# Cross-attention in a decoder layer: key chunks added on GpSimd before the ones products, transposes of x placed earlier

**Profile.** One profiled execution on the slowest core, in us unless ns is written; L12 is line 12 of the kernel. 1 busy time (PEld: TensorE's weight loads), 2 busy tenths in 40 slices (PEclk: granted clock), 3 DMA queues, 4 the chain that ended last, 5 costly groups with the idle time before them and its releaser, 6 DMA issues. The chain is left out here.

```text
span 1927.5 us, 40124 instructions
## 1 busy us (share of the span) xinstructions
PE 1788.4 (93%) x14248; PEld 1489.0 (77%) x14248; DVE 1158.9 (60%) x2059; ACT 698.8 (36%) x1450; POOL 468.6 (24%) x552
## 2 busy tenths in 40 slices
PE   3999999999999997689999999999869999999998
PEld 2778888888888875567787777777558989889896
DVE  5576777777777764367777777777644233333323
ACT  6444445544444431434434434443331111111111
POOL 3234444444444331212312222221200000000000
PEclk8899999999999997889999999999879999999999
DMA  4111121111111110735455444544160110101010
GB/s 137 23 32 46 50 57 41 41 42 42 41 41 55 43 43 12 215 84 139 110 126 125 122 122 123 128 114 116 46 215 23 43 44 22 44 22 44 22 44 22
DMA packets 165801, 137.68 MB, mean 71 GB/s; under 512 B 65136, under 2 KB 135792, under 8 KB 165744
## 3 DMA queue, kind: packets, MB, share of 16 engines
q1 hardware_dynamic: 165744, 136.93, 25.8%
HBM read 57.70 MB, written 28.31 MB: 45 GB/s over the span
## 5 line engine op out<-in xcount | busy, mean ns | idle before, releaser
L92 PE MATMUL f_bank<-f_xt_hi,f_w 128*128 128x256 f32 x1024 | 292.3, 285 | 1.8 <-DVE f_xt_lo L2003 1.8
L94 PE MATMUL f_bank<-f_xt_hi,f_w 128*128 128x256 f32 x1024 | 290.2, 283 | 0.0
L93 PE MATMUL f_bank<-f_xt_lo,f_w 128*128 128x256 f32 x1024 | 288.6, 282 | 0.0
L2013 DVE TENSOR_SCALAR f_hq<-f_bank,f_b 128x256 fp8e4<-128x256 f32 x128 | 61.8, 483 | 253.0 <-ACT f_hq L1969 252.3
L1969 ACT ACTIVATE f_hq<-f_bank,f_b 128x256 fp8e4<-128x256 f32 x128 | 60.5, 473 | 402.6 <-PE f_bank L94 402.6
L92 PEld LDWEIGHTS f_bank<-f_xt_hi,f_w 128*128 128x128 f32 x1024 | 193.9, 189 | 3.9 <-issue 2.1
L93 PEld LDWEIGHTS f_bank<-f_xt_lo,f_w 128*128 128x128 f32 x1024 | 194.6, 190 | 0.4
L94 PEld LDWEIGHTS f_bank<-f_xt_hi,f_w 128*128 128x128 f32 x1024 | 192.6, 188 | 0.0
L1645 DVE TENSOR_REDUCE c_mx<-c_bank 128x2 f32<-128x512 f32 x256 | 164.9, 686 | 36.8 <-PE c_bank L1395 36.8
L1560 ACT ACTIVATE c_pt<-c_bank 128x512 f32<-128x512 f32 x256 | 132.2, 615 | 89.6 <-PE c_bank L1412 89.6
L1660 DVE RECIPROCAL c_rec<-c_bank 128x256 f32<-128x256 f32 x64 | 112.5, 1758 | 53.9 <-PE c_bank L1428 52.3
(11 more groups left out here) (225 smaller groups left out, 4514.7 us busy)
## 6 DMA issues: line engine op xcount, KB each, us to landing
c_kst<-c_k_hi SPq DMA_DIRECT2D x128, 128.0 KB, 2.3
c_qst<-c_q_hi SPq DMA_DIRECT2D x128, 128.0 KB, 3.4
d_xt<-in_xt SPq DMA_DIRECT2D x16, 518.0 KB, 4.5
d_xn<-in_x SPq DMA_DIRECT2D x16, 512.0 KB, 3.6
x_scratch<-d_xn SPq DMA_DIRECT2D x16, 512.0 KB, 2.8
c_xr<-x_scratch SPq DMA_DIRECT2D x16, 512.0 KB, 4.7
c_kst<-c_k_lo SPq DMA_DIRECT2D x64, 128.0 KB, 2.3
c_qst<-c_q_lo SPq DMA_DIRECT2D x64, 128.0 KB, 3.2
```

The lines of the kernel that those rows point to most:

```text
L92: pe.matmul(out, lhi, rhi, start=first, stop=False)
L93: pe.matmul(out, lhi, rlo, start=False, stop=False)
L94: return pe.matmul(out, llo, rhi, start=False, stop=last)
L2013: dve.tensor_scalar(hq[:, par, m, :], bank[j % 4][:, L:2 * L], b1[:, m:m + 1], 0.0, ALU.add, ALU.max, saturate=False)\
```

**Timings so far.**

| what | value |
|---|---|
| time, median of 3 | 1929.85 us |
| the profiled execution: its own time, its span | 1929.35 us, 1927.5 us |
| TensorE busy, share of the span | 1788.4 us, 93% |
| VectorE busy | 1158.9 us, 60% |
| ScalarE busy | 698.8 us, 36% |
| GpSimd busy | 468.6 us, 24% |
| 870 to 1290 us (full steps of the cross-attention): TensorE, VectorE, ScalarE, GpSimd busy | 409.0, 314.6, 186.1, 96.7 us of 420 |
| granted TensorE clock in that stretch | 1.00 |
| mean of one there: maximum, reciprocal, its product, x remainder | 685, 1758, 425, 681 ns |

**Computes.**

```python
qh = (q @ Wq + bq).reshape(B, LQ, 16, 32).transpose(0, 2, 1, 3)
kh = (k @ Wk + bk).reshape(B, LKV, 16, 32).transpose(0, 2, 1, 3)
vh = (v @ Wv + bv).reshape(B, LKV, 16, 32).transpose(0, 2, 1, 3)
scores = jnp.einsum('bhqd,bhkd->bhqk', qh, kh) / np.sqrt(32)
attn = jax.nn.softmax(scores, axis=-1)
out = jnp.einsum('bhqk,bhkd->bhqd', attn, vh)
x = layernorm(x + out.transpose(0, 2, 1, 3).reshape(B, LQ, 512) @ Wo + bo)
```

**Patch.** Each group's two key chunks of exponentials are added on GpSimd, and the ones products run on the sum, half as many, one group later than the products with the values. Products and sums of the four groups now have four banks, 4 to 7. The transposes of x for batch b+2 come behind the first four scores instead of behind the last group, with the copy and the remainder of x on ScalarE and VectorE moved forward accordingly, and x is loaded one batch earlier. The context has one buffer instead of two. The last group's sums and its normalization come between the first maxima and the second key projection. The maxima are transposed into bank 2 instead of bank 0, and no longer wait for the query remainders.

```diff
@@ SyncE
             def load(b, par):
-                after(sp, cx_los, b, back=2)
-                sp.dma_start(cx[par][:, :, :], ...)
+                after(sp, cx_los, b, back=1)
+                sp.dma_start(cx[:, :, :], ...)
+
+            def load_x(b, par):
                 after(sp, x_bo, b, back=2)
                 sp.dma_start(xr[par][:, :, :], ...)
...
+                if ahead > 2:
+                    load_x(plus(b, 3), 1 - par)
@@ TensorE
             def project_keys(b, j):
-                after(pe, outs, b, GROUPS - 1 + j, 2)
+                after(pe, outs, b, j + 1, 2)
...
             def project_values(b, c):
-                after(pe, xt_los, b)
+                after(pe, cx_los, b)
+                after(pe, outs, b, c + 3, 2)
+                after(pe, vs, b, back=1)
...
-            def weigh(b, par, g):
+            def weigh(b, par, g, newest):
                 after(pe, exps, b, GH * (g + 1))
                 after(pe, vs, b)
                 if g >= 2:
-                    after(pe, outs, b, g - 1)
+                    after(pe, outs, b, g + 1, 1)
+                    after(pe, xt_los, newest)
                 else:
                     after(pe, y_s, b, 4, 1)
-                for left, lhs in ((0, v[par]), (L, None)):
-                    for c in range(NC):
-                        for j in range(GH):
-                            h = GH * g + j
-                            last = pe.matmul(bank[4 + g % 2][j * DH:(j + 1) * DH, left:left + L],
-                                             ones[:, :] if lhs is None else lhs[:, c, h * DH:(h + 1) * DH],
-                                             pt[:, h % SLOTS, c * L:(c + 1) * L], start=c == 0, stop=c == NC - 1)
+                for c in range(NC):
+                    for j in range(GH):
+                        h = GH * g + j
+                        last = pe.matmul(bank[4 + g][j * DH:(j + 1) * DH, 0:L], v[par][:, c, h * DH:(h + 1) * DH],
+                                         pt[:, h % SLOTS, c * L:(c + 1) * L], start=c == 0, stop=c == NC - 1)
+                last.then_inc(av_mm.sem, 1)
+
+            def weight_sums(b, g):
+                after(pe, boths, b, g + 1)
+                for j in range(GH):
+                    last = pe.matmul(bank[4 + g][j * DH:(j + 1) * DH, L:2 * L], ones[:, :], both[g % 2][:, j, :], start=True, stop=True)
                 last.then_inc(pv_mm.sem, 1)
 
-            def transpose_max(b, newest):
+            def transpose_max(b):
                 after(pe, maxes, b)
-                after(pe, q_los, newest)
                 for c in range(NC):
-                    last = pe.transpose(bank[0][0:H2, c * P:(c + 1) * P], mx[:, c, :], ident[:, :])
+                    last = pe.transpose(bank[2][0:H2, c * P:(c + 1) * P], mx[:, c, :], ident[:, :])
...
                 for h in range(GH):
                     scores(b, par, h, ahead)
+                if ahead > 1:
+                    transpose_x(mb_, par)
                 for g in range(1, GROUPS):
                     for j in range(GH):
                         scores(b, par, g * GH + j, ahead)
-                    weigh(b, par, g - 1)
-                weigh(b, par, GROUPS - 1)
+                    weigh(b, par, g - 1, plus(b, ahead))
+                    if g > 1:
+                        weight_sums(b, g - 2)
+                weigh(b, par, GROUPS - 1, plus(b, ahead))
+                weight_sums(b, GROUPS - 2)
...
-                if ahead > 1:
-                    transpose_x(mb_, par)
                 maxes_of(0)
                 for j in range(2):
                     if ahead > 1:
                         project_keys(mb_, j)
+                    if j == 0:
+                        weight_sums(b, GROUPS - 1)
                 maxes_of(2)
@@ ScalarE
             def exponent(b, h):
                 after(act, st_mm, b, h + 1)
                 g = h // GH
                 if h % GH == 0:
-                    after(act, pv_mm, b, (g - 1) if g >= 2 else GROUPS + g - 1, 0 if g >= 2 else 1)
+                    after(act, av_mm, b, (g - 1) if g >= 2 else GROUPS + g - 1, 0 if g >= 2 else 1)
+                    after(act, boths, b, (g - 1) if g >= 2 else GROUPS + g - 1, 0 if g >= 2 else 1)
...
                     exponent(b, h)
-                    if h == H2 - GH - 1 and ahead > 1:
+                    if h == GH and ahead > 1:
+                        x_high(mb_)
+                    if h == GH + 2 and ahead > 1:
                         context_high(mb_, par)
-                    if h == H2 - 3:
+                    if h == H2 - 1:
                         out_high(b, 0)
                 out_high(b, 1)
                 out_high(b, 2)
                 if ahead > 1:
-                    x_high(mb_)
+                    high(mb_, par, k_mm, 4, bk, k_hi, k_his, kst_in)
                 out_high(b, GROUPS - 1)
@@ VectorE
             def normalize(b, g):
-                bk_ = bank[4 + g % 2]
+                bk_ = bank[4 + g]
                 after(dve, pv_mm, b, g + 1)
...
-                for g in range(GROUPS):
+                if ahead > 1:
+                    x_low(mb_)
+                for g in range(GROUPS - 1):
                     normalize(b, g)
...
                 some(range(0, 2))
-                if ahead > 1:
-                    x_low(mb_)
+                normalize(b, GROUPS - 1)
                 some(range(2, 4))
@@ GpSimd
+            def both_chunks(b, g):
+                after(pool, exps, b, GH * (g + 1))
+                after(pool, pv_mm, b, (g - 1) if g >= 2 else GROUPS + g - 1, 0 if g >= 2 else 1)
+                first = GH * g % SLOTS
+                chunks = pt[:, first:first + GH, :]
+                pool.tensor_tensor(both[g % 2][:, :, :], chunks[:, :, 0:L], chunks[:, :, L:2 * L], ALU.add).then_inc(boths.sem, 1)
...
             def step(b, par, ahead):
+                both_chunks(b, 0)
                 if ahead > 1:
                     context_low(plus(b, 2), par)
+                for g in range(1, GROUPS):
+                    both_chunks(b, g)
                 for g in range(GROUPS):
                     out_low(b, g)
```

More of the change, by code:

```diff
@@ L72, in steps, with far_steps @@
         step((it, 1), 1, 2, True)
+    step((B // 2 - 1, 0), 0, 1, True)
+    step((B // 2 - 1, 1), 1, 0, True)
+def far_steps(eng, step):
+    step((0, 0), 0, 3, False)
+    step((0, 1), 1, 3, True)
+    with eng.Fori(1, B // 2 - 2) as it:
+        step((it, 0), 0, 3, True)
+        step((it, 1), 1, 3, True)
+    step((B // 2 - 2, 0), 0, 3, True)
+    step((B // 2 - 2, 1), 1, 2, True)
     step((B // 2 - 1, 0), 0, 1, True)
@@ L1161, in cross_layer @@
         bv = sb("bv", [P, KT])
-        bv_rows = sb("bv_rows", [P, KT, P])
         bo = sb("bo", [P, D])
         xr = [sb(f"xr{i}", [P, NC, D]) for i in range(2)]
-        cx = [sb(f"cx{i}", [P, CT, L]) for i in range(2)]
+        cx = sb("cx", [P, CT, L])
         cx_hi = sb("cx_hi", [P, CT, L], F32R)
@@ L1182, in cross_layer @@
         pt = sb("pt", [P, SLOTS, NC * L])
-        rec = sb("rec", [P, L])
+        both = [sb(f"both{i}", [P, GH, L]) for i in range(2)]
+        bv_rows = both[0][:, :, :].rearrange("p h n -> p (h n)")[:, 0:KT * P].rearrange("p (k n) -> p k n", k=KT)
         o = sb("o", [P, GROUPS, L])
@@ L1200, in cross_layer @@
         st_mm = sig("st_mm", H2)
+        av_mm = sig("av_mm", GROUPS)
         pv_mm = sig("pv_mm", GROUPS)
@@ L1221, in cross_layer @@
         cx_los = sig("cx_los", 1)
+        boths = sig("boths", GROUPS)
         o_los = sig("o_los", GROUPS)
@@ L1266, in load @@
             def load(b, par):
-                after(sp, cx_los, b, back=2)
-                sp.dma_start(cx[par][:, :, :], io["ctxt"][index(b)].rearrange("(k p) t -> p k t", p=P)).then_inc(cx_in[par], 16)
+                after(sp, cx_los, b, back=1)
+                sp.dma_start(cx[:, :, :], io["ctxt"][index(b)].rearrange("(k p) t -> p k t", p=P)).then_inc(cx_in[par], 16)
+            def load_x(b, par):
                 after(sp, x_bo, b, back=2)
@@ L1304, in _ @@
             load((0, 0), 0)
+            load_x((0, 0), 0)
             load_weight(1)
@@ L1310, in _ @@
             load((0, 1), 1)
+            load_x((0, 1), 1)
             load_weight(3)
@@ L1320, in _ @@
             stack_maxes((0, 0), 0)
+            load_x((0, 2), 0)
             def step(b, par, ahead, behind):
@@ L1330, in step @@
                     stack_keys(plus(b, 2), par)
+                if ahead > 2:
+                    load_x(plus(b, 3), 1 - par)
                 if ahead:
                     stack_maxes(plus(b, 1), 1 - par)
-            steps(sp, step)
+            far_steps(sp, step)
             store((B // 2 - 1, 1), 1)
@@ L1340, in _ @@
         def _(pe):
-            for x in (xt_mm, k_mm, q_mm, v_mm, sm_mm, st_mm, pv_mm, mt_mm, wo_mm):
+            for x in (xt_mm, k_mm, q_mm, v_mm, sm_mm, st_mm, av_mm, pv_mm, mt_mm, wo_mm):
                 x.open(pe)
@@ L1447, in project_out @@
```

(29 more changed lines are left out.)

**Outcome.** The kernel needs nearly the same time, 0.23% more.

The changed kernel takes 1932.71 us (median of 13 executions, 1931.23 to 1934.81), beside 1928.80 us for the kernel before (13 executions): the ratio is 1.0023, 95% interval 1.0015 to 1.0032. It is slower, by 3.9 us.

The account below looks back on a forecast made before the run. It took TensorE as the bound, with two places per batch where VectorE decides. Net plus 0.3 us a batch makes plus 4 us over fourteen full batches, the last two add about 0.5: 1934 us, range 1915 to 1946.

Parts of the forecast that it names:

- GpSimd's addition: Adding a group's two key chunks on GpSimd: about 2.4 us for the 1024 columns of one addition.
- The four groups' halved products: Ones products on TensorE, halved in all four groups: some 2.0 us of TensorE saved a batch.
- The third normalization: On VectorE, begins near 13.3 us after a batch's first score, just when the fourth began before the change.
- The chain behind it: ScalarE copies and context remainder, second addition ending near 9.6 us, exponentials from the thirteenth to the last, third sum at 13.2.
- The first query projection: Behind the maxima, where VectorE sets the pace: comes 0.9 to 1.0 us later.
- The exchange on VectorE: Behind the third normalization, the fourth normalization (2.2 us) takes the place of the x remainder (1.3).
- The transposition of the maxima: On TensorE, no longer waits for the query remainders: gives back about 0.65 us a batch with the restart.
- The step that failed: Net of all terms: plus 0.3 us a batch, plus 4 us over fourteen full batches; last two add about 0.5.
- The strongest way to the other side: Second addition ends before the thirteenth exponential is due: third normalization 1.3 us earlier, about 1 us gained a full batch, 1915 us.
- The saved products: Halved ones products on TensorE, some 2.0 us a batch: little of it expected to reach the end.

**Why the predicted time was right, and where the prediction was wrong.**

The main cause: the change takes 1.8 us of products a batch from TensorE, in a place where TensorE then waits, and puts the fourth normalization of a batch (2.2 us on VectorE) between the row maxima, where VectorE sets the pace. The query projections behind it come 0.66 to 0.78 us later, and the transposition of the maxima, which no longer waits for the query remainders, gives 0.79 us back. So the full steps, each the work of TensorE on one batch with the projections of a later one, break even: steps 1 to 13 differ by 0.92 us out of 476. The 3.9 us by which the kernel became slower come from the ends of the pipeline: by one trace of each kernel 2.45 us in the first step (step 0), 1.46 us in step 14, 1.09 us in step 15 and all behind it. Of the last two, 0.5 us and 0.7 to 1.0 us lie ahead of the step's output projection and come back in other runs with this order; the rest is of the size by which stretches with the same code differ between runs.

The prediction said 1934 us and slower; 1932.71 us were measured. Point by point:

- GpSimd's addition was put at 2.4 us and measured 2.38. The Trainium skill, GPSIMD Engine Reference, section 3.1, gives about 2.6 cycles an element for a two-input operation at 1.2 GHz; an estimate from that page is 2.2 us for 1024 elements, without the fixed part of an instruction, for which the page has no figure on GpSimd. The traces agree with the slope: 735 ns for 256 columns and 2383 ns for 1024 make 2.15 ns an element, and leave about 0.19 us fixed.
- The four groups' halved products were to save 2.0 us of TensorE a batch. A group's sums take 0.61 us in place of 1.05, so it is 1.8.
- The third normalization was forecast near 13.3 us into the step, and started at 13.08 and 13.35. The chain behind it (copies on ScalarE, second addition, thirteenth exponential) ran as described: the exponential waited 1.46 us for the addition.
- The first query projection was forecast 0.9 to 1.0 us later, and came 0.66 and 0.78 later. The exchange on VectorE (2.2 us in, 1.3 us out) was right; the normalization before it starts 0.25 and 0.15 us earlier than its counterpart did, which had been taken as equal.
- The transposition of the maxima, freed from its wait for the query remainders, was to give back 0.65 us, and gave 0.79. With this wait put back alone, the kernel took 1943.46 us, 10.8 more, 0.8 a step.
- The step that failed is the sum: "Net, plus 0.3 us a batch, over fourteen full batches plus 4 us; the last two add about 0.5." The net is minus 0.07 a batch in steps 1 to 13, and the ends add 5.0 us by the traces rather than 0.5. Two errors of opposite sign cancelled, so it was luck that the time came out close.
- The first step was counted as a full one. It took 40.18 us in place of 37.73. With the transposes and the maxima changed alone, without any addition on GpSimd, it took 40.26, so the excess comes with the moved transposes. Their place now is ahead of most scores, when x of batch 2 (load issued at 831.3 us) needs 4.6 us to land, and ScalarE's copy of the transposed x, behind which exponentials stand, starts 6.5 us into this step and 2.9 us into later ones. TensorE waits 1.4 us and its granted clock returns to full about 4 us later, but this is only a small part of it: with the transposes moved later in that one step TensorE did not wait for x, the clock came back 0.7 us later into the step than before, not 4, and the step still took 39.70 us, with the copy of x at 6.1 us. That the late copy is the rest is read from the traces; no run took the copy out of the way.
- The strongest way to the other side, that without the wait for the second addition each batch gains 1 us, was wrong in its size. With half of each addition left out the wait went and the third group's sums were ready 0.8 us earlier, but the third normalization began only 0.18 us earlier, directly behind the second on VectorE, and a step became only 0.14 us shorter (1931.17 us in all).
- The saved products were rightly expected to bring little. With every remaining ones product done twice, which puts back 1.8 us a batch, the kernel took 1945.67 us: 13.0 more, 0.7 a full step, not the 28 us that this work takes on TensorE in 16 steps.
- That VectorE sets the pace behind the scores is shown by the last reciprocal done as a copy: 1.34 us less on VectorE a batch, 0.9 to 1.0 us less a full step, and 17.0 us less in all (1915.74 us).

The half of the change with the transposes and the maxima is worth having: alone it takes 1925.30 us, 0.20% less than before, with 0.6 us a full step gained and 2.5 us lost in the first. The half with the additions costs the rest, 7.4 us between the two medians. What stays open is how step 14's 1.46 us divide between the later sums (0.5 us up to its output projection) and the granted clock, which came back at a different point of that step in different runs (the step took 34.38 to 35.48 us in profiles of kernels whose code for it is the same), what the dropped wait of the maxima alone, without the moved transposes, would give, and what the smaller parts of the change do that no run took alone, such as the copy of the keys moved ahead of the last output copy on ScalarE.

**What to carry to other kernels.**

Before work is taken off the busiest engine, ask what that engine does in that place while the work is gone: here TensorE is busy for 97% of the full steps before the change, and 1.8 us of its work were worth 0.7. Work that moves to another engine has to be followed to the next hand-over in each engine's fixed order, as an operation may be free where it leaves and dear where it arrives. Count the first and last rounds of a software pipeline on their own: loads that are a round early in the middle are late in the first round, and fillers that hide a wait are missing in the last.

**What the hardware showed besides.**

A VectorE operation can stand still beside a GpSimd addition. The scaling of 512 columns from SBUF to SBUF takes 0.53 us in the kernel before; beside the first addition of a step it takes 2.59 us, and ends 0.29 us after the addition does. Groups from 870 to 1290 us of the changed kernel:

```profile
L1713 DVE TENSOR_SCALAR c_x<-c_x,c_mv,c_rs 128x512 f32<-128x512 f32 x24 | 37.4, 1556 | 10.0 <-POOL c_rs L1809 10.0
```

Two such scalings stand in a step, one of them beside an addition, so the mean is 1556 ns. With additions of half the length it is 1008 ns, and without additions 532. This agrees with the Trainium skill, GPSIMD Engine Reference, section 8, which says that GpSimd shares its SBUF interfaces with VectorE and contends with instructions in a 2-port mode or with two SBUF inputs. The scaling reads one tensor, so only the first of the two can be meant; its mode stands in no trace. The reciprocals, which read PSUM, keep their 1754 ns beside additions. The stall costs nothing here, since VectorE waits 1.02 us for the first group's sums after it.
